# A gate buffer laid out by tile, and one half of every tile converted on VectorE

**Profiler page.** The page is one execution under the profiler, slowest core; times in us unless marked ns, Lnnn a source line. Parts: engine busy times, 40 slices in busy tenths (PEclk is TensorE's granted clock), DMA queues, the critical chain, the costliest instruction groups (busy, mean ns, idle before and its releaser), DMA issues.

```text
span 566.4 us, 8235 instructions
## 1 busy us (share of the span) xinstructions
PE 487.9 (86%) x2572; PEld 325.1 (57%) x2572; DVE 458.4 (81%) x591; ACT 369.8 (65%) x521; POOL 155.2 (27%) x214
## 2 busy tenths in 40 slices
PE   1964887888888789976999989999989899699997
PEld 1854666776676577763444444444434344588886
DVE  1462799999999999956999889999979999665553
ACT  1343477887888787544555579999968887534340
POOL 1412297788678867620000000000000000000000
PEclk9986799999999999996999999899999899699999
DMA  8860000010000001010000000000000000144433
GB/s 277 260 169 1 1 20 19 20 38 19 19 27 29 19 20 39 19 56 2 0 0 0 0 0 1 1 0 0 0 1 1 0 0 1 37 123 136 133 126 111
DMA packets 18947, 24.38 MB, mean 43 GB/s; under 512 B 2152, under 2 KB 13420, under 8 KB 18928
## 3 DMA queue, kind: packets, MB, share of 16 engines
q1 hardware_dynamic: 18112, 24.14, 13.2%
q10 hardware_dynamic: 816, 0.00, 0.1%
HBM read 14.70 MB, written 9.44 MB: 43 GB/s over the span
## 4 chain that ended last, share of the span: by engine, by line
PE 40%; DVE 33%; issue 17%; ACT 8%; POOL 1%; DVEq 1%; ACTq 0%; POOLq 0%
PE PSUM L652 20%; PE PSUM L725 13%; DVE BIG L1149 10%; DVE WORK L1145 4%; DVE st L1114 3%; DVE BIG L1314 3%; DVE gmax L1304 3%; PE PSUM L502 2%; ACT WORK L972 2%; DVE WORK L1321 2%; PE PSUM L538 2%; DVE WORK L1130 1%; ACT WORK L1027 1%; ACT WORK L1031 1%; PE PSUM L595 1%
## 5 line engine op out<-in xcount | busy, mean ns | idle before, releaser
L652 PE MATMUL PSUM<-XQ,WT 128*128 (+1 forms) x936 | 208.5, 386 | 13.2 <-ACT WORK L1031 4.7
L652 PEld LDWEIGHTS PSUM<-XQ,WT 128*128 128x128 f16 x936 | 92.4, 99 | 129.0 <-issue 17.4
L538 PE MATMUL PSUM<-BIG 128*128 128x288 f32 x384 | 102.6, 414 | 7.3 <-DVE WT L1110 7.3
L538 PEld LDWEIGHTS PSUM<-BIG 128*128 128x128 f32 x384 | 72.3, 194 | 24.8 <-DVE WT L1110 7.4
L725 PE MATMUL PSUM<-WT,XQ 128*128 128x256 f16 x648 | 72.1, 275 | 0.0
L725 PEld LDWEIGHTS PSUM<-WT,XQ 128*128 128x128 f16 x648 | 63.9, 99 | 8.1 <-issue 0.2
L472 POOL PARTITION_ALL_REDUCE tot<-amax x4 | 1.5, 373 | 229.0 <-DVE amax L1230 229.0
L1149 DVE RECIPROCAL BIG<-BIG 128x579 f32<-128x579 f32 x16 | 59.9, 3745 | 1.6 <-POOL BIG L406 1.6
L941 ACT COPY BIG<-PSUM 128x512 f32 (+1 forms) x54 | 31.6, 585 | 34.7 <-PE PSUM L652 34.7
L555 PE MATMUL PSUM<-BIG,WORK 128*128 128x256 f32 x128 | 34.5, 392 | 22.9 <-DVE WORK L1152 22.9
L1055 ACT ACTIVATE WORK<-BIG,sc 128x1536 int16 (+1 forms) x17 | 26.7, 1574 | 34.1 <-DVE XQ L1415 34.1
(11 more groups left out here) (131 smaller groups left out, 799.6 us busy)
## 6 DMA issues: line engine op xcount, KB each, us to landing
h_scratch<-WORK SPq DMA_DIRECT2D x18, 256.0 KB, 2.0
XQ<-h_scratch SPq DMA_DIRECT2D x18, 256.0 KB, 2.7
XQ<-in_txt SPq DMA_DIRECT2D x16, 256.0 KB, 2.7
out<-WORK SPq DMA_DIRECT2D x16, 256.0 KB, 2.2
WORK<-in_x SPq DMA_DIRECT2D x3, 512.0 KB, 7.6
BIG<-in_L_tok_W SPq DMA_DIRECT2D x1, 768.0 KB, 4.9
BIG<-in_L_ffn_w_gate SPq DMA_DIRECT2D x1, 768.0 KB, 9.5
WT<-in_L_ffn_w_up SPq DMA_DIRECT2D x1, 768.0 KB, 11.1
```

What stands on the lines that cost most here:

```text
L538: last = nc.tensor.matmul(PSUM[:, bank + oh, 0:SEQS * T], projT[n][:, ih, oh * P:(oh + 1) * P], xm[p][:, ih * SEQS * T:(ih + 1) * SEQS * T ...
L652: last = nc.tensor.matmul(PSUM[:, m, :], wT[a][:, ih, m * P:(m + 1) * P], xq[:, bass.ds(j, 1), 2 * b:2 * b + 2, ih, :].rearrange("p j r t ...
```

**Old kernel.**

| | before |
|---|---|
| time, median of 3 runs | 568.95 us (566.88 to 569.59) |
| span of the profiled execution | 566.4 us |
| TensorE (PE) busy | 487.9 us, 86% |
| VectorE (DVE) busy | 458.4 us, 81% |
| ScalarE (ACT) busy | 369.8 us, 65% |
| 359 to 375 us: PE, DVE, ACT busy | 16.00, 15.29, 15.97 of 16 us |
| 391 to 417 us: PE, DVE, ACT busy | 26.00, 25.65, 22.27 of 26 us |

**Task.**

```python
def act_qdq(x):
    qmax = 2.0 ** (ACT_BITS - 1) - 1.0
    scale = jnp.maximum(jnp.max(jnp.abs(x)) / qmax, 1e-12)
    return jnp.clip(jnp.round(x / scale), -qmax - 1.0, qmax) * scale
...
x = act_qdq(x)
up = act_qdq(x @ lpbq_dequant(w_up).T)
gate = act_qdq(x @ lpbq_dequant(w_gate).T)
sig = fixed_qdq_u16(jax.nn.sigmoid(gate))
gate = act_qdq(gate * sig)
o = act_qdq(gate * up)
return o @ lpbq_dequant(w_down).T
```

**Modification.** The buffer `gate` was laid out as (block, token): half a tile was three runs of 512 elements. It is now laid out as (tile, block, token in tile): half a tile is one run of 1,536. The integer and sigmoid buffers are addressed as one run too. VectorE converts the second half of every tile instead of every second tile, 9 units instead of 5, and ScalarE 11 instead of 15. The loops of ScalarE are written anew for that.

```diff
-        gate = BIG[:, :].rearrange("p (m t) -> p m t", m=M)
+        gate_halves = BIG[:, :].rearrange("p (j m r t) -> p j m r t", j=NF, m=M, r=2)
+
+        def gate(j, a, b):
+            return BIG[:, bass.ds((j * M + a) * FT, (b - a) * FT)]
...
-        gq = [WORK[:, k * U:(k + 1) * U].bitcast(I16).rearrange("p (m t) -> p m t", m=3) for k in (0, 1, 12, 8)]
+        gq = [WORK[:, k * U:(k + 1) * U].bitcast(I16) for k in (0, 1, 12, 8)]
...
-                nc.scalar.activation(gq[q][:, 0:b - a], gate[:, a:b, bass.ds(j * FT, FT)], ACT.Copy,
+                nc.scalar.activation(gq[q][:, 0:(b - a) * FT], gate(j, a, b), ACT.Copy,
                                      scale=col("gate_factor")).then_inc(S["gq_ready"], 1)
...
-            def at(k):
-
-                return [(*unit, j, q % 4) for q, (unit, j) in enumerate(
-                    [(unit, 2 * k + 1 + s) for s in range(3) for unit in units(2 * k + 1 + s, 2)][:5])]
+            def at(j):
+
+                return [(*unit, j, (2 * j + 2) % 4 + p) for p, unit in enumerate(units(j, 2))]
+
+            def tile(j, nxt, q):
+
+                here, there = ([(*unit, t, b + p) for p, unit in enumerate(units(t, 2))] for t, b in ((j, q), (nxt, 2 - q)))
+                sigmoid(*here[0], "gq_ready", j + 3)
+                sigmoid(*here[1], "gq_dve", j + 1, there[0])
...
             with act.Fori(0, (NF - 3) // 2) as k:
-                now = at(k)
-                sigmoid(*now[0], "gq_ready", 3 * k + 4)
-                sigmoid(*now[1], "gq_dve", k + 2, now[2])
-                sigmoid(*now[2], "gq_ready", 3 * k + 5, now[3])
-                sigmoid(*now[3], "gq_ready", 3 * k + 6, now[4])
...
+                tile(2 * k + 1, 2 * k + 2, 0)
+                tile(2 * k + 2, 2 * k + 3, 2)
+            tile(NF - 2, NF - 1, 0)
...
             def integers_ahead(n, p, a, b, j):
 
                 if n >= 4:
-                    dve.wait_ge(S["g2_ready"], n - 3)
-                nc.vector.tensor_scalar(gate_buffer(n)[:, 0:b - a], gate[:, a:b, j * FT:(j + 1) * FT], col("gate_factor"),
+                    dve.wait_ge(S["g2_ready"], n - 3 if n < 2 * NF + 1 else n - 2)
+                nc.vector.tensor_scalar(gate_buffer(n)[:, 0:(b - a) * FT], gate(j, a, b), col("gate_factor"),
                                         None, ALU.mult).then_inc(S["gq_dve"], 1)
...
-                    if j % 2 == 0 and p == 0:
+                    if p == 0:
                         integers_ahead(*units(j + 1, 2)[1], j + 1)
```

More of the change, by code:

```diff
@@ L132, in fused_block @@
         U = 3 * FT // 2
-        gq = [WORK[:, k * U:(k + 1) * U].bitcast(I16).rearrange("p (m t) -> p m t", m=3) for k in (0, 1, 12, 8)]
-        sq = [WORK[:, (2 + k) * U:(3 + k) * U].bitcast(U16).rearrange("p (m t) -> p m t", m=3) for k in range(2)]
-        sg = [WORK[:, (4 + 2 * k) * U:(6 + 2 * k) * U].rearrange("p (m t) -> p m t", m=3) for k in range(2)]
+        gq = [WORK[:, k * U:(k + 1) * U].bitcast(I16) for k in (0, 1, 12, 8)]
+        sq = [WORK[:, (2 + k) * U:(3 + k) * U].bitcast(U16) for k in range(2)]
+        sg = [WORK[:, (4 + 2 * k) * U:(6 + 2 * k) * U] for k in range(2)]
         up_kept = WORK[:, 8 * U:8 * U + M * FT].rearrange("p (m t) -> p m t", m=M)
@@ L940, in gate_copies @@
                     act.wait_ge(S["g_psum"], M * j + m + 1)
-                    nc.scalar.copy(gate[:, m, bass.ds(j * FT, FT)], PSUM[:, m, :]).then_inc(S["g_sb"], 1)
+                    nc.scalar.copy(gate(j, m, m + 1), PSUM[:, m, :]).then_inc(S["g_sb"], 1)
                     if m == 1 and ahead is not None:
@@ L962, in gate_integers @@
                     act.wait_ge(S["g2_ready"], n - 3 if q or not isinstance(n, int) else n - 2)
-                nc.scalar.activation(gq[q][:, 0:b - a], gate[:, a:b, bass.ds(j * FT, FT)], ACT.Copy,
+                nc.scalar.activation(gq[q][:, 0:(b - a) * FT], gate(j, a, b), ACT.Copy,
                                      scale=col("gate_factor")).then_inc(S["gq_ready"], 1)
             def sigmoid(n, p, a, b, j, q, made, count, ahead=None):
-                g, r = sg[p][:, 0:b - a], sq[p][:, 0:b - a]
+                g, r = sg[p][:, 0:(b - a) * FT], sq[p][:, 0:(b - a) * FT]
                 act.wait_ge(S[made], count)
@@ L971, in sigmoid @@
                     act.wait_ge(S["sq_ready"], n - 1)
-                nc.scalar.activation(g, gq[q][:, 0:b - a], ACT.Sigmoid, scale=col("gate_step")).then_inc(S["sg_ready"], 1)
+                nc.scalar.activation(g, gq[q][:, 0:(b - a) * FT], ACT.Sigmoid, scale=col("gate_step")).then_inc(S["sg_ready"], 1)
                 if ahead:
@@ L983, in _ @@
                 act.wait_ge(S[f"h2_out{p}"], 16 * (NALL // 2))
-            def at(k):
-                return [(*unit, j, q % 4) for q, (unit, j) in enumerate(
-                    [(unit, 2 * k + 1 + s) for s in range(3) for unit in units(2 * k + 1 + s, 2)][:5])]
-            now = [(*unit, 0, q) for q, unit in enumerate(first_units())] + [at(0)[0]]
+            def at(j):
[4 more added lines that the diff above has]
+                sigmoid(*here[1], "gq_dve", j + 1, there[0])
+            now = [(*unit, 0, q) for q, unit in enumerate(first_units())] + [at(1)[0]]
             gate_integers(*now[0])
@@ L998, in _ @@
             with act.Fori(0, (NF - 3) // 2) as k:
-                now = at(k)
-                sigmoid(*now[0], "gq_ready", 3 * k + 4)
-                sigmoid(*now[1], "gq_dve", k + 2, now[2])
-                sigmoid(*now[2], "gq_ready", 3 * k + 5, now[3])
-                sigmoid(*now[3], "gq_ready", 3 * k + 6, now[4])
[L1004 to L1010, removed]
+                tile(2 * k + 1, 2 * k + 2, 0)
+                tile(2 * k + 2, 2 * k + 3, 2)
+            tile(NF - 2, NF - 1, 0)
+            third, fourth = at(NF - 1)
+            fourth = (*fourth[:-1], 0)
+            for (n, p, a, b, j, q), made, count in ((third, "gq_ready", NF + 2), (fourth, "gq_dve", NF)):
+                sigmoid(n, p, a, b, j, q, made, count)
                 for m in range(a, b):
@@ L1026, in factors @@
                     act.wait_ge(S["o_ready"], n - 1)
-                nc.scalar.activation(g2q[p][:, 0:b - a], gate[:, a:b, bass.ds(j * FT, FT)], ACT.Copy,
+                nc.scalar.activation(g2q[p][:, 0:(b - a) * FT], gate(j, a, b), ACT.Copy,
                                      scale=col("g2_factor")).then_inc(S["g2q_ready"], 1)
@@ L1030, in factors @@
                     act.wait_ge(S["d_psum"], M * j + b)
-                nc.scalar.activation(uq[p][:, 0:b - a], up[:, a:b, :], ACT.Copy,
+                nc.scalar.activation(uq[p][:, 0:(b - a) * FT].rearrange("p (m t) -> p m t", t=FT), up[:, a:b, :], ACT.Copy,
                                      scale=col("up_factor")).then_inc(S["uq_ready"], 1)
@@ L1051, in product_integers @@
                     n = 2 * j + p
+                    src = gate_halves[:, bass.ds(j, 1), :, p, :].rearrange("p j m t -> p (j m) t")
                     if later(j):
@@ L1054, in product_integers @@
                     if later(j) or p:
-                        nc.scalar.activation(oq[p], gate[:, :, bass.ds(n * CT, CT)], ACT.Copy,
+                        nc.scalar.activation(oq[p], src, ACT.Copy,
                                              scale=col("o_factor")).then_inc(S["oq_ready"], 1)
@@ L1058, in product_integers @@
                     for s in range(SEQS):
-                        nc.scalar.activation(oq[p][:, :, s * P:(s + 1) * P], gate[:, :, s * P:(s + 1) * P], ACT.Copy,
+                        nc.scalar.activation(oq[p][:, :, s * P:(s + 1) * P], src[:, :, s * P:(s + 1) * P], ACT.Copy,
                                              scale=col("o_factor")).then_inc(S["oq_ready"], 1)
@@ L1270, in gate_max @@
                 dve.wait_ge(S["g_sb"], M * j + b)
-                nc.vector.tensor_reduce(gmax[:, 0, bass.ds(n, 1)], gate[:, a:b, bass.ds(j * FT, FT)],
-                                        AX.XY, ALU.max, apply_absolute_value=True).then_inc(S["g_max"], 1)
+                nc.vector.tensor_reduce(gmax[:, 0, bass.ds(n, 1)], gate(j, a, b),
+                                        AX.X, ALU.max, apply_absolute_value=True).then_inc(S["g_max"], 1)
             def gate_top(n, p, a, b, j):
-                nc.vector.tensor_reduce(gmax[:, 4, bass.ds(n, 1)], gate[:, a:b, bass.ds(j * FT, FT)],
-                                        AX.XY, ALU.max).then_inc(S["g_tops"], 1)
+                nc.vector.tensor_reduce(gmax[:, 4, bass.ds(n, 1)], gate(j, a, b),
+                                        AX.X, ALU.max).then_inc(S["g_tops"], 1)
             with dve.Fori(0, (NF - 3) // 2) as k:
@@ L1313, in gate_times_sigmoid @@
                 dve.wait_ge(S["sq_ready"], n + 1)
-                nc.vector.tensor_tensor_reduce(gate[:, a:b, j * FT:(j + 1) * FT], gate_buffer(n)[:, 0:b - a], sq[p][:, 0:b - a],
+                nc.vector.tensor_tensor_reduce(gate(j, a, b), gate_buffer(n)[:, 0:(b - a) * FT], sq[p][:, 0:(b - a) * FT],
```

(4 more changed lines are left out.)

**Outcome.** The kernel needs nearly the same time, 0.45% less.

The kernel now takes 565.38 us against 567.82 us for the kernel before in the same comparison (medians of 20 runs each), a ratio of 0.9955 with a 95% interval of 0.9943 to 0.9968. That is 2.44 us, or 0.45%, less.

A forecast was written before the change was run, and what follows sets the result against it. The prediction took VectorE, at 15.2 us per pair of tiles, to become the sigmoid stage's limit in place of ScalarE at 15.9. Waits of -2.3 and conversions of +0.4 gave -1.9 us: 567.0 us, range 564.8 to 569.2.

The forecast's parts named there:

- within 0.5%: Whole kernel: a time within 0.5% of the kernel before, chance 0.62; faster by more 0.28, slower by more 0.10.
- ScalarE sets the pace up to about 391 us: Sigmoid stage, about 350 to 391 us: ScalarE runs back to back and VectorE waits for it, 2.3 us in all.
- from there VectorE alone is full: Sigmoid stage from 391 us to its end: only VectorE is fully busy.
- ScalarE's work per pair of tiles: Sigmoid stage: four conversions of 1.46 us a slot leave ScalarE, its work per pair falling from 15.9 to about 14.45 us.
- The conversion drops from 1.80 to about 1.0 us: VectorE's conversion in the sigmoid stage: with one run on both sides 1.0 us, a slot of 0.92 instead of 1.72.
- The other row that was called on: Evidence for the fast conversion: 290 elements times a column took 372 ns, so a column as factor doesn't prevent the pace.
- VectorE becomes the limit: Sigmoid stage: VectorE needs 15.2 us per pair of tiles and limits; TensorE needs 15.4 us, with some 2 us slack.
- The reductions and copies keep their pace: Reductions and copies: no change, since they move one element at a time in either layout.
- The way to slower: Conversion stays at 1.72 us, VectorE pays six instead of three, +5.2 less 2.3, kernel at 571.9 us.
- The sum, -1.9 us: After 354.7 us in the sigmoid stage: waits -2.3 and conversions +0.4, net -1.9 us.
- that of the waits: Sigmoid stage: VectorE's waits for ScalarE's 16-bit sigmoid before every fourth product vanish, -2.3 us.
- The conversions came out: VectorE after 354.7 us: six conversions at 0.92 us instead of three at 1.72, +0.4 us.

**Why the prediction was right, and where its sum was short.**

The main cause of the 2.4 us is that the sigmoid stage changed its limit from ScalarE to VectorE while VectorE's own work stayed constant. Four conversions left ScalarE (from 76.28 to 71.19 us busy in the stage). VectorE took them at no cost, because each conversion fell from 1.80 to 1.01 us (nine for 9.1 us instead of five for 9.0). VectorE's waits on ScalarE fell from 2.3 to 0.4 us, and the stage from 80.96 to 78.58 us. Neither part does it alone: the new layout without the move left the stage at 80.84 us (kernel ratio 0.9991, 0.9974 to 1.0008), and the move in the old layout lengthened it to 84.99 us (ratio 1.0073, 1.0047 to 1.0099).

The number says less than the mechanism. The forecast was 567.0 us with a range of 564.8 to 569.2, which holds the measured 565.38 us, but also the 567.82 us of the unchanged kernel. It was taken off 568.95 us, the median of three runs, where twenty runs gave 567.82; 1.1 of the 1.6 us between forecast and measurement are that, and 0.5 us are the size of the gain (1.9 us forecast, 2.44 measured). At 0.45% less (0.32 to 0.57%) the kernel ended just inside the "within 0.5%" that was given most of the chance.

Point by point:

- *ScalarE sets the pace up to about 391 us, and from there VectorE alone is full.* The first is right: with the layout alone the conversions saved VectorE 4.0 us and its waits grew from 2.3 to 5.4 us. The second holds for VectorE, but ScalarE had next to no slack there: with the layout alone VectorE waited 0.57 us for it at 402.26 us, once the conversion at 393.96 us was fast.
- *ScalarE's work per pair of tiles falls to about 14.45 us.* Measured 2 x 7.29 = 14.58 us.
- *The conversion drops from 1.80 to about 1.0 us once both sides are one run.* Measured 1.007 us. The copy of 1,024 f32 elements in 694 ns, already in the trace before, was the right evidence. The other row that was called on, 290 elements times a column in 372 ns, is no faster per element than the old conversion until some 200 ns of fixed time are taken off (an estimate, worked out at the end).
- *VectorE becomes the limit at 15.2 us per pair of tiles, and TensorE, at 72 x 0.213 = 15.4 us with a slack of some 2 us, doesn't.* Measured 15.24 us. The product is 15.3 us, still more than VectorE's. The maxima of the up product waited 0.1 us for TensorE in all, so it wasn't the limit, but it stands close behind: its last pause was 0.16 us long, and then it ran without one to the end of the stage.

```profile
357.16 58.45 PE L655 MATMUL PSUM<-XQ,WT 128*128 x270 [0.16 <-DVE gmax L1308]
```

- *The reductions and copies keep their pace.* They did: 1,745 and 1,744 ns for the maxima over the gate buffer, and 584 ns before and after for ScalarE's copies into it.
- *The way to slower: the conversion stays at 1.72 us a slot, and the kernel ends 2.9 us later.* The direction is right: the move in the old layout took 3.9 us longer (572.18 against 568.28). The size was short: only the six conversions behind the second tile were counted. The one in the second tile itself had no slack either. In that run the product behind it starts 356.19 - 336.43 = 19.76 us into the stage, in the kernel before 354.70 - 336.61 = 18.09, so that one conversion alone cost 1.67 us. In the kernel after, the two conversions before it had shortened, and the product starts when ScalarE's rounding is done, as before: 353.67 - 335.59 = 18.08.
- *The sum, -1.9 us.* Measured -2.38 us in the stage and -2.44 in the medians. The term that was mis-sized is that of the waits. It took the idle time as the profile states it, 2.3 us. But an instruction that has nothing to wait for starts a little before the one ahead of it has ended, and one that waited doesn't. By starts the three waits cost 0.95 + 0.80 + 0.80 = 2.55 us: two products with a maximum between them start 3.34 to 3.35 us apart, over the waits 4.30, 4.14 and 4.14 us. The second of them, in the kernel before:

```profile
370.76 1.75 DVE L1314 CUSTOM_DVE_ANT_0 BIG<-WORK 128x1536 f32<-128x1536 int16 x1
...
374.90 1.76 DVE L1314 CUSTOM_DVE_ANT_0 BIG<-WORK 128x1536 f32<-128x1536 int16 x1 [0.71 <-ACT WORK L979]
```

The conversions came out at 6 x 0.93 - 3 x 1.72 = +0.4 us, as forecast. The last 0.22 us lie at the end of the stage, and nothing had pointed to them.

That end, in the chain of waits of the kernel before (start, length, what):

```profile
414.65 1.68 DVE gmax L1304
...
416.41 0.18 DVE top L1363
416.60 0.24 issue
416.84 0.24 DVE amax L1230 x2
...
417.16 0.38 POOL tot L472
```

and in that of the kernel after:

```profile
411.47 1.68 DVE gmax L1308
...
413.23 0.18 DVE top L1367
413.42 0.02 issue
413.44 0.24 DVE amax L1234 x2
...
413.76 0.38 POOL tot L475
```

The steps are the same, and only the gap ahead of the last two reductions of VectorE differs, 0.24 or 0.02 us. From the last product to the end of the stage the two kernels with the old order of conversions took 4.68 us (kernel before) and 4.67 us (layout alone), and the three with the new order 4.46 us each. So it goes with the order of the conversions and not with the layout. The instructions at this place and what they wait for are the same in either order; with the new one, four more stand ahead of them in VectorE's program. What brings the gap stays open.

**What to carry to other kernels.**

Where two engines hand work to each other and run almost level, a saving on one ends in a wait on the other. Here neither half of the change shortened the kernel (-0.12 and +4.03 us in the stage), and both together gave -2.38 us: work the limits per tile of both engines, before and after, and look for the move that lowers the larger one.

**What the runs showed of the hardware.**

The same elements at the same places, multiplied by the same column, took 1,795 or 1,004 ns, by whether the two operands were written as three rows of 512 or as 2 x 3 x 256. The factor is 1.79, not 2, which fits a fixed part beside a part by element: half of (1,795 - f) plus f is 1,004 at f = 213 ns, an estimate from these two durations. A wait cost 0.08 to 0.09 us more than the profile's idle figure (0.95 against 0.87, 0.80 against 0.71), since the overlap of two instructions that follow each other without a wait is lost with it: a maximum takes 1.75 us, and the product behind it starts 1.67 us after it.

The granted clock of TensorE fell in this stage in two of the five kernels. In the kernel before, TensorE paused for 2.15 us, started again at 354.88 us, and from about 356.3 to 359.5 us the clock granted was 0.50, the lower of its two levels (1.2 instead of 2.4 GHz); with the move in the old layout, a pause of 2.1 us was followed by the same. These are the two in which VectorE's conversions took 1.80 us; in the other three, where they took 1.0 us and TensorE's pause at this place 1.2 us, the clock stayed at 1.00 through the whole stage. Pauses of 1.97 us at the start of the stage had no such fall behind them in any of the five. The fall cost the stage nothing that shows, as VectorE's maxima waited 0.0 us for TensorE in both kernels that had it.
